# Leaving out twelve idle matmuls between y and the product of chunk 2

## The chip, the cores and the metric

The kernel runs on the eight cores of one Trainium2 chip. Each core works on its own 256 of the 2048 rows; all cores read the same weights, and no core waits for another. The time is in device microseconds, that of the slowest core.

## What is computed

x has 32 batches of 64 rows and 512 columns. Each batch picks one of 8 small matrices and one bias; y is their product with x plus the bias; a feed-forward layer with weights rounded to -s, 0 or s per group of 64 follows, and its result is added to x.

```python
def reference(x, itok_B_0_7, fside_8xS_0, L0_cond_weights, L0_ffn_W_fc, L0_ffn_W_proj):
    ...
        w = weights[subjects]
        b = bias[subjects]
        out = jnp.einsum('bct,bcd->bdt', x, w)
        out = out + b[:, :, None]
    ...
            wb = w.astype(jnp.bfloat16)
            wg = wb.reshape(-1, group_size)
            scale = jnp.clip(jnp.mean(jnp.abs(wg), axis=-1, keepdims=True), 1e-08, None)
            q = jnp.clip(jnp.round(wg / scale), -1.0, 1.0)
            qs = (q * scale).reshape(w.shape).astype(w.dtype)
    ...
        w1 = _ternary_weight(W_fc, GROUP)
        h = jnp.einsum('bsd,hd->bsh', x, w1)
        h = jnp.square(jax.nn.relu(h))
        hn = _rms_norm(h)
        w2 = _ternary_weight(W_proj, GROUP)
        return jnp.einsum('bsh,dh->bsd', hn, w2)
    x = x + _L0_ffn_ref(_L0_cond_ref(x, itok_B_0_7, L0_cond_weights, fside_8xS_0), L0_ffn_W_fc, L0_ffn_W_proj)
```

## The kernel before

The weights come as 13 chunks, 9 of W_fc (chunk 0 and 1 have 512 columns a partition, the others 1024) and 4 of W_proj (2048 columns). POOL issues their loads at the start, in order. The order on every engine is written out by hand, and semaphores tie the engines together.

Each chunk c takes this way:

- absolute(c) on VectorE (L407): w_abs from w_raw, after the chunk's load has landed and, from chunk 2 on, after means(c - 2).
- means(c) on TensorE (L627): four matmuls with block_mean give the mean of each group in mean_ps. It waits for absolute(c) and, since there is one mean_ps, for half(c - 1).
- half(c), shift(c) and difference(c) on VectorE (L413, L421, L429): half the scale out of mean_ps, a shifted copy of it, and w_diff.
- digit(c) on ScalarE (L292): a Tanh that makes -1, 0 or 1 of w_diff.
- scale(c) on VectorE (L437) and widen(c) on ScalarE (L299), or scale_direct(c) on VectorE alone (L444): the final weights in wt.
- first_product(c, i) on TensorE (L643): eight matmuls of 256 columns into z_ps, four with y_hi and four with y_lo. Chunk 0 and 1 have one such product, chunks 2 to 8 two. The chunks of W_proj go to projection(c, j) (L680) instead.

Before the products stands y: y_product (L696) and y_bias (L701) on TensorE, then y_hi on ScalarE and y_lo on VectorE. Behind them come relu, squares and the split of h into h_hi and h_lo, a sum of h over a DMA that adds, the norm, and the last sum with x.

idle(n) (L689) issues n matmuls of 512 columns of the zero tile warm into warm_ps, a bank that the projections overwrite later. They wait for nothing but the first, and nothing waits for them. 14 stand at the start of TensorE's program, before y_product(0), and 12 in four places between y and the product of chunk 2.

VectorE's order around the change is: absolute(2), y_low(0), half(2), y_low(1), absolute(3), scale_direct(1), half(3), shift(2), absolute(4), difference(2), shift(3), half(4), difference(3), absolute(5), scale(2), shift(4), half(5), absolute(6), difference(4).

Of the kernel before, what the change touches and what calls it, by code (L numbers as in the profile page):

```python
# [79 lines left out]
def build_adaln_ffn(nc, small, x, w_all, out):  # L80
# [10 lines left out]
    with ExitStack() as ctx:  # L91
# [157 lines left out]
        def wait_wt_free(eng, c):  # L249

            kind, q, _, _ = CHUNKS[c]
            if kind == "proj" and NQ + q >= W_BUFS:
                eng.wait_ge(z_mm, 4 * (NQ + q - W_BUFS + 1))
# [366 lines left out]
        def _(pe):  # L620
            def means(c):
                pe.wait_ge(abs_ready, c + 1)
                if c > 0:
                    pe.wait_ge(half_ready, c)
                n = width(c)
                for t in range(TILES):
                    mm = nc.tensor.matmul(mean_ps[:, 0:n], block_mean[:, :], tiled(part(w_abs, c))[:, t, :],  # L627
                                          start=(t == 0), stop=(t == TILES - 1))
                mm.then_inc(mean_mm, 1)

            def first_product(c, i):

                _, q, a, _ = CHUNKS[c]
                if i == 0:
                    wait_final(pe, c)
                    if q >= 2:
                        pe.wait_ge(relu_done, q - 1)
                j = a + i
                for t in range(TILES):
                    if c == 0 and t % 2 == 0:  # L640
                        pe.wait_ge(y_lo_ready, t // 2 + 1)
                    for y in (y_hi, y_lo):
                        mm = nc.tensor.matmul(z_ps[:, q % 2, j * ROWS:(j + 1) * ROWS], fc_stationary(q, j, t),  # L643
                                              y[:, t, :], start=(t == 0 and y is y_hi),
                                              stop=(t == TILES - 1 and y is y_lo))
                mm.then_inc(z_mm, 1)
# [40 lines left out]
            def idle(n):  # L687
                for _ in range(n):
                    nc.tensor.matmul(warm_ps, warm[:, 0:P], warm[:, :], start=True, stop=True)  # L689
# [9 lines left out]
            def y_bias(bank):  # L699
                for bias in (bias_hi, bias_lo):  # L700
                    mm = nc.tensor.matmul(y_ps[:, bank * 512:(bank + 1) * 512], ones8_r[:, :],  # L701
                                          bias[:, :, :].rearrange("n b c -> n (b c)").unsqueeze(1).to_broadcast(
                                              [N_SUBJ, 2, ROWS]), start=False, stop=(bias is bias_lo),
                                          skip_group_check=True)
                mm.then_inc(y_mm, 1)
# [10 lines left out]
            pe.wait_ge(bias_lo_ready, 1)  # L716
            y_bias(0)
            y_bias(1)
            idle(2)
            means(2)  # L720
            idle(5)
            means(3)
            first_product(0, 0)
            means(4)
            first_product(1, 0)
            idle(2)
            means(5)
            idle(3)
            means(6)
            first_product(2, 0)  # L730
            first_product(2, 1)
# [111 lines left out]
```

## Time and profile before

| | us |
|---|---|
| median of 3 runs | 65.39 (65.02 to 65.68) |
| profiled execution | 64.78 |
| its span on the slowest core (core 7) | 63.0 |
| spans of the 8 cores | 62.4 to 63.0 |
| TensorE matmuls busy | 53.7 (85% of the span) |
| VectorE busy | 50.4 (80%) |
| ScalarE busy | 43.3 (69%) |

PE is TensorE, PEld its weight loads, DVE VectorE, ACT ScalarE, SP SyncE. The span runs from the first to the last instruction of a core. PEclk is the granted clock of TensorE, where 1.00 stands for 2.4 GHz and 0.50 for 1.2 GHz; the records of it begin with a rise, and a stretch ahead of that rise is shown as 1.00 too, so there the pace of the matmuls tells the clock. A matmul's record includes the time until its result is out, so records of matmuls that follow each other overlap: the pace is the distance from start to start.

### The profile page before, as it was taken

The page shows a single profiled execution, that of the slowest core. Times are in us where ns is not written, and L with a number is a line of the kernel's source. Part 1 is how long each engine was busy: PE and PEld are TensorE (multiplying, and loading weights), DVE is VectorE, ACT ScalarE, POOL GpSimd, SP SyncE. Part 2 cuts the span into 40 slices and gives each one's busy share as a digit, 9 for nine tenths or more (in the row PEclk, how much of TensorE's full clock was granted, in tenths as well). Part 3 has the DMA queues.
Part 4 walks back from the last instruction along what each step waited for, and adds up shares of the span by engine and source line. Part 5 has one row for each costly group of instructions (what it writes and reads, how often), then busy time and mean ns, then how long its engine had stood idle before and what let it go on. Part 6 is the DMA issues. An engine that isn't in the chain of part 4 may idle for free.

```text
span 63.0 us, 941 instructions; the slowest of 8 cores (62.4 to 63.0 us)
## 1 busy us (share of the span) xinstructions
PE 53.7 (85%) x326; PEld 41.1 (65%) x326; DVE 50.4 (80%) x100; ACT 43.3 (69%) x49; POOL 9.5 (15%) x23
## 2 busy tenths in 40 slices
PE   2998099898998999989999969999999994999700
PEld 0332098238855999939799748975888893988300
DVE  4418988999999999999999999997499209993440
ACT  5606633900497999999999999999999997600000
POOL 3999970000000000000000000000005000004000
PEclk9999999999999999999999999999999999999998
DMA  0599999999999999999800000000001950000044
GB/s 0 86 285 174 140 176 159 151 174 142 164 152 180 187 169 172 193 169 159 156 16 0 0 0 10 0 0 0 5 0 31 206 96 0 0 0 0 0 165 168
DMA packets 2740, 6.12 MB, mean 97 GB/s; under 512 B 304, under 2 KB 560, under 8 KB 2736
## 3 DMA queue, kind: packets, MB, share of 16 engines
q0 software_dynamic: 2016, 4.72, 47.8%
q1 hardware_dynamic: 720, 1.35, 7.2%
q8 instruction: 2, 0.03, 0.2%
q14 instruction: 2, 0.02, 0.1%
HBM read 9.21 MB, written 0.52 MB: 155 GB/s over the span
## 4 chain that ended last, share of the span: by engine, by line
PE 28%; DVE 25%; issue 15%; DMA 14%; ACT 12%; DVEq 1%; ACTq 0%
PE z_ps L643 10%; DVE w_diff L429 8%; DMA h<-h 7%; PE acc_ps L680 7%; DMA small_sb<-small 7%; PE mean_ps L627 6%; ACT w_tern L292 3%; PE z_ps L696 3%; ACT h L324 3%; ACT wt L299 3%; DVE w_abs L407 3%; DVE w_tern L437 3%; DVE h_lo L461 2%; ACT h L313 2%; DVE wt L444 1%
## 5 line engine op out<-in xcount | busy, mean ns | idle before, releaser
L292 ACT ACTIVATE w_tern<-w_diff 128x1024 int16<-128x1024 bf16 (+2 forms) x13 | 16.3, 1251 | 5.7 <-DVE w_diff L429 5.6
L643 PE MATMUL z_ps<-y_hi,wt 128*128 128x256 f32 x64 | 16.5, 296 | 0.2 <-ACT wt L299 0.2
L643 PE MATMUL z_ps<-y_lo,wt 128*128 128x256 f32 x64 | 15.6, 282 | 0.0
L680 PE MATMUL acc_ps<-wt,h_hi 128*128 128x512 f32 x32 | 13.2, 412 | 1.5 <-DVE wt L444 0.9
L643 PEld LDWEIGHTS z_ps<-y_hi,wt 128*128 128x128 f32 x64 | 12.2, 190 | 1.1 <-ACT wt L299 0.7
L680 PE MATMUL acc_ps<-wt,h_lo 128*128 128x512 f32 x32 | 12.5, 392 | 0.0
L643 PEld LDWEIGHTS z_ps<-y_lo,wt 128*128 128x128 f32 x64 | 12.2, 191 | 0.1
L429 DVE TENSOR_TENSOR w_diff<-w_raw,w_off 128x1024 int16<-128x1024 int16 (+2 forms) x13 | 10.5, 808 | 0.1
L299 ACT CAST wt<-w_tern 128x1024 fp32r<-128x1024 bf16 (+1 forms) x8 | 9.6, 1200 | 0.8 <-DVE w_tern L437 0.7
L627 PE MATMUL mean_ps<-w_abs,block_mean 128*128 128x256 bf16 (+2 forms) x52 | 9.2, 299 | 1.0 <-DVE w_abs L407 0.9
L689 PE MATMUL acc_ps<-warm 128*128 128x512 bf16 x26 | 8.1, 453 | 1.2 <-DVE warm L464 1.2
L444 DVE TENSOR_TENSOR wt<-w_tern,w_half 128x512 fp32r<-128x512 int16 (+1 forms) x9 | 8.3, 922 | 0.0
L680 PEld LDWEIGHTS acc_ps<-wt,h_hi 128*128 128x128 f32 x32 | 6.0, 188 | 3.2 <-DVE wt L444 1.1
L270 POOL DMA_DIRECT2D w_raw<-w_all x13 | 7.2, 559 | 0.8 <-POOLq L820 0.8
L413 DVE TENSOR_SCALAR w_half<-mean_ps 128x256 bf16<-128x256 f32 (+2 forms) x13 | 6.3, 484 | 1.1 <-PE mean_ps L627 0.9
L627 PEld LDWEIGHTS mean_ps<-w_abs,block_mean 128*128 128x128 bf16 x52 | 4.0, 97 | 4.7 <-DVE w_abs L407 3.1
L437 DVE TENSOR_TENSOR w_tern<-w_tern,w_half 128x1024 bf16<-128x1024 int16 (+1 forms) x8 | 6.3, 786 | 1.0 <-ACT w_tern L292 0.9
L680 PEld LDWEIGHTS acc_ps<-wt,h_lo 128*128 128x128 f32 x32 | 6.0, 188 | 1.0
L281 POOL DMA_DIRECT2D h<-h x1 | 0.9, 892 | 38.2 <-ACT h L324 38.2
L407 DVE TENSOR_SCALAR w_abs<-w_raw 128x1024 int16<-128x1024 int16 (+2 forms) x13 | 6.3, 481 | 0.0
L689 PEld LDWEIGHTS acc_ps<-warm 128*128 128x128 bf16 x26 | 2.7, 112 | 4.8 <-issue 2.5
L461 DVE TENSOR_TENSOR h_lo<-h,h_hi 128x1024 fp32r<-128x1024 f32 x4 | 4.9, 1219 | 0.0
(53 smaller groups left out, 52.4 us busy)
## 6 DMA issues: line engine op xcount, KB each, us to landing
w_raw<-w_all POOLq DMA_DIRECT2D x4, 512.0 KB, 21.6
w_raw<-w_all POOLq DMA_DIRECT2D x7, 256.0 KB, 12.9
x_sb<-x SPq DMA_DIRECT2D x2, 256.0 KB, 5.2
h<-h POOLq DMA_DIRECT2D x1, 512.0 KB, 4.6
out<-x_sb SPq DMA_DIRECT2D x2, 256.0 KB, 2.1
small_sb<-small SPq DMA_DIRECT2D x1, 291.0 KB, 4.2
w_raw<-w_all POOLq DMA_DIRECT2D x2, 128.0 KB, 6.5
```

What stands on the lines that cost most here:

```text
L270: pool.dma_start(raw(c), w_all[P * first_column(c):P * (first_column(c) + columns(c))] .rearrange("(p n) -> p n", p=P)).then_inc(w_in[c], 16)
L292: nc.scalar.activation(part(w_tern, c).bitcast(I16), part(w_diff, c).bitcast(BF16), ACT.Tanh, scale=DIGIT_SCALE).then_inc(digit_ready, 1)
L299: nc.scalar.copy(final_of(c)[:, 0:n], part(w_tern, c)[:, 0:n]).then_inc(widened, 1)
L407: nc.vector.tensor_scalar(part(w_abs, c).bitcast(I16), raw(c).bitcast(I16), 0x7FFF, None, ALU.bitwise_and).then_inc(abs_ready, 1)
L413: nc.vector.tensor_scalar(w_half[:, c, 0:n], mean_ps[:, 0:n], HALF_FLOOR, None, ALU.max).then_inc(half_ready, 1)
L429: nc.vector.tensor_tensor(tiled(part(w_diff, c)), tiled(raw(c)).bitcast(I16), w_off[:, c % D_BUFS, 0:n].unsqueeze(1).to_broadcast([P, TILE ...
L437: nc.vector.tensor_tensor(t, t.bitcast(I16), half_of(c, n), ALU.mult).then_inc(scaled, 1)
L444: nc.vector.tensor_tensor(tiled(final_of(c))[:, n:, :], digits[:, n:, :], half_of(c, TILES - n), ALU.mult).then_inc(direct_ready, 1)
L627: mm = nc.tensor.matmul(mean_ps[:, 0:n], block_mean[:, :], tiled(part(w_abs, c))[:, t, :], start=(t == 0), stop=(t == TILES - 1))
L643: mm = nc.tensor.matmul(z_ps[:, q % 2, j * ROWS:(j + 1) * ROWS], fc_stationary(q, j, t), y[:, t, :], start=(t == 0 and y is y_hi), stop=(t ...
L680: mm = nc.tensor.matmul(acc_ps[:, m, :], h_part[:, q, j, rows], tiled(final_of(c))[:, j, :], start=(q == 0 and j == 0 and h_part is h_hi), ...
L689: nc.tensor.matmul(warm_ps, warm[:, 0:P], warm[:, :], start=True, stop=True)
```

## The change

The four calls of idle() between y_bias(1) and first_product(2, 0) are taken out of TensorE's program: 2 + 5 + 2 + 3 matmuls. The 14 at the start stay.

```diff
             y_bias(0)
             y_bias(1)
-            idle(2)
             means(2)
-            idle(5)
             means(3)
             first_product(0, 0)
             means(4)
             first_product(1, 0)
-            idle(2)
             means(5)
-            idle(3)
             means(6)
             first_product(2, 0)
             first_product(2, 1)
```

On TensorE, from the last bias product of y (L701) to the start of first_product(0, 0) (L643), the order was this; warm is the idle tile, mean_ps the four matmuls of a means(c), first means(2) and then means(3):

```order
L701 MATMUL z_ps<-bias_lo,ones_r 128x512
L689 MATMUL acc_ps<-warm 128x512 x2
L627 MATMUL mean_ps<-w_abs,block_mean 128x256 x4
L689 MATMUL acc_ps<-warm 128x512 x5
L627 MATMUL mean_ps<-w_abs,block_mean 128x256 x4
L643 MATMUL z_ps<-y_hi,wt 128x256
L643 MATMUL z_ps<-y_lo,wt 128x256
```

In the changed kernel the same place, where the eight matmuls are means(2) and means(3), reads:

```order
L701 MATMUL z_ps<-bias_hi,ones_r 128x512
L701 MATMUL z_ps<-bias_lo,ones_r 128x512
L627 MATMUL mean_ps<-w_abs,block_mean 128x256 x8
L643 MATMUL z_ps<-y_hi,wt 128x256
L643 MATMUL z_ps<-y_lo,wt 128x256
```

Seven idle matmuls are gone there, and means(2) and means(3) follow each other directly. The other five went in the same way from around means(5), between first_product(1, 0) and first_product(2, 0). Nothing else on TensorE and nothing on VectorE, ScalarE, POOL or SP moved.

## Rows read from the trace of the kernel before

**Rows 1.** First line of the page: the span and the cores' spans.

```profile
span 63.0 us, 941 instructions; the slowest of 8 cores (62.4 to 63.0 us)
```

**Rows 2.** Chain that ended last, in order of time: start us, us, what.

```profile
16.71 0.00 DVE w_half L413
...
20.14 1.06 ACT w_tern L292
```

**Rows 3.** Timeline of core 7, TensorE: start us, us, instruction, [idle before].

```profile
7.81 1.13 PE L696 MATMUL z_ps<-cond_w,x_sb 128*128 128x128 f32 x8 [1.82 <-ACT cond_w L348]
...
11.16 0.38 PE L701 MATMUL z_ps<-bias_lo,ones_r 8*128 8x512 f32 x1
...
12.37 0.61 PE L627 MATMUL mean_ps<-w_abs,block_mean 128*128 128x256 bf16 x4 [0.29 <-DVE w_abs L407]
12.82 1.24 PE L689 MATMUL acc_ps<-warm 128*128 128x512 bf16 x5
14.43 0.61 PE L627 MATMUL mean_ps<-w_abs,block_mean 128*128 128x256 bf16 x4 [0.37 <-DVE w_abs L407]
...
15.60 0.28 PE L643 MATMUL z_ps<-y_hi,wt 128*128 128x256 f32 x1
15.72 0.28 PE L643 MATMUL z_ps<-y_lo,wt 128*128 128x256 f32 x1
16.03 0.61 PE L627 MATMUL mean_ps<-w_abs,block_mean 128*128 128x256 bf16 x4
...
17.44 0.60 PE L689 MATMUL acc_ps<-warm 128*128 128x512 bf16 x2
18.10 0.61 PE L627 MATMUL mean_ps<-w_abs,block_mean 128*128 128x256 bf16 x4
...
19.56 0.61 PE L627 MATMUL mean_ps<-w_abs,block_mean 128*128 128x256 bf16 x4 [0.21 <-DVE w_abs L407]
```

**Rows 4.** The same timeline, VectorE: half(3), absolute(4), half(4), absolute(5).

```profile
15.08 0.42 DVE L413 TENSOR_SCALAR w_half<-mean_ps 128x256 bf16<-128x256 f32 x1
...
15.55 0.42 DVE L407 TENSOR_SCALAR w_abs<-w_raw 128x1024 int16<-128x1024 int16 x1
...
16.68 0.42 DVE L413 TENSOR_SCALAR w_half<-mean_ps 128x256 bf16<-128x256 f32 x1
...
17.62 0.42 DVE L407 TENSOR_SCALAR w_abs<-w_raw 128x1024 int16<-128x1024 int16 x1
```

**Rows 5.** All waits of VectorE over the span: us, times, longest.

```profile
DVE fold_sb L451 <- DMA h<-h: 2.6, 1, 2.6
DVE x_sb L616 <- PE acc_ps L680: 1.7, 1, 1.7
DVE itok_f L482 <- DMA small_sb<-small: 1.6, 1, 1.6
DVE row_f L468 <- POOL row_i L275: 0.9, 1, 0.9
DVE w_tern L437 <- ACT w_tern L292: 0.9, 1, 0.9
DVE w_half L413 <- PE mean_ps L627: 0.9, 3, 0.4
DVE warm L464 <- PEq L820: 0.9, 1, 0.9
```

**Rows 6.** Stretches, core 7 then core 0: length, PE busy, clock, DMA.

```profile
6.00:7.00 1.00, 0.00 (x0) 1.00 1.21 184
...
59.00:60.00 1.00, 0.38 (x2) 1.00 0.00 0
...
62.00:63.00 1.00, 0.00 (x0) 0.74 0.07 23
...
58.00:59.00 1.00, 0.91 (x5) 1.00 0.00 0
...
61.00:62.00 1.00, 0.00 (x0) 0.73 0.63 236
```

**Rows 7.** Idle matmuls: core 7 (min/median/max ns; first 14); core 0 (group; first 14).

```profile
L689 PE MATMUL acc_ps<-warm x26: 379/379/631, 1.2 to 19.0; 128*128 128x512 bf16 x26
1.20 4.79 PE L689 MATMUL acc_ps<-warm 128*128 128x512 bf16 x14 [1.20 <-DVE warm L464]
...
L689 PE MATMUL acc_ps<-warm 128*128 128x512 bf16 x12 | 5.3, 632 | 1.2 <-DVE warm L464 1.2
1.20 5.97 PE L689 MATMUL acc_ps<-warm 128*128 128x512 bf16 x14 [1.20 <-DVE warm L464]
```

## Prediction

> **What bounds the kernel now.** I read the page first. The span of the profiled execution is 63.0 us and its eight cores lie between 62.4 and 63.0 [rows 1]; that execution took 64.78 us, so 1.8 us lie outside the span. The median of the three runs shown, 65.39, is 0.61 above it. No engine is full: the last chain hands the work from VectorE to ScalarE to TensorE and back. So I read the chain of waits in order of time next, where the change lies: around 16.7 us it passes through w_half (VectorE, L413), and at 20.14 through a digit of ScalarE (w_tern, L292) [rows 2]. The reader is to see that the chunks are a relay: absolute(c) on VectorE, means(c) on TensorE, half(c), shift(c), difference(c) on VectorE, digit(c) on ScalarE, and so on to the products.
>
> The timeline gives the relay's slack. means(3) runs 14.43 to 15.04 on TensorE, half(3) starts at 15.08; means(4) runs 16.03 to 16.64, half(4) starts at 16.68 [rows 3, 4]. In both places VectorE takes the mean 0.04 us after it exists. Whatever makes means(4) later makes half(4) later by the same time, and behind half(4) in VectorE's fixed order stand difference(3), absolute(5), scale(2) and all the rest. VectorE's waits in the whole trace are short, and none of them is for a weight load [rows 5]: nothing that lands at a fixed time would take up a delay.
>
> **The change, part by part.** Twelve matmuls of 512 columns go, in four places: 2 before means(2), 5 before means(3), 2 before means(5), 3 before means(6). No other engine's program changes, no DMA moves, and no wait is added or dropped.
>
> Taken as work, they cost nothing now. Each waits for nothing and fills time in which TensorE waits for an absolute() of VectorE: TensorE still stands idle 0.29 us before means(2), 0.37 before means(3), 0.21 before means(6), each ended by w_abs [rows 3]. Only means(5) has no such idle time: its two idle matmuls end at 18.04 (17.44 + 0.60), and absolute(5) ends at 18.04 too (17.62 + 0.42) [rows 3, 4]. means(5) starts 0.06 us after that, and means(4) started 0.06 after its absolute (15.97 to 16.03), with no idle matmul in front. So the hold is 0.00 to 0.01 us, and the direct gain of the whole change is **0.0 us**, bounded by 0.01.
>
> Taken as activity, they are what keeps TensorE from standing still. Between the end of y's last bias product (11.16 + 0.38 = 11.54) and means(3) at 14.43 lie 2.89 us. Before, TensorE is busy in all but 0.66 of it (0.29 + 0.37). After, it does only means(2) there, 0.61 us, with pauses of 0.83 us (11.54 to 12.37) and 1.45 us (12.98 to 14.43) [rows 3]. The question is whether the granted clock falls from 2.4 to 1.2 GHz for that.
>
> The trace has a row on either side. Kept: on core 7 TensorE ran the 14 first matmuls until 5.99 and then nothing until 7.81, 1.82 us in one piece, and the granted clock stayed at 1.00 [rows 3, 6, 7]. Fell: at the end of the kernel. On core 0 the last matmul ends at 58.91 and the mean clock of 61 to 62 is 0.73, which is 0.46 us at full and 0.54 at half speed: it fell at 61.46, 2.55 us after the last matmul. On core 7 the last ends at 59.38 and the mean clock of 62 to 63 is 0.74, so it fell at 62.48, 3.10 us after [rows 6]. The changed stretch lies between: no single pause is as long as the 1.82 us that were kept, but 2.28 us of 2.89 are idle, and in the kept stretch solid work stood on both sides of the one pause, here 0.61 us of work stands between two. I take it as nearer to the tails: in the 2.89 us before its fall core 0 had worked from 58.57 to 58.91, 0.34 us; in the 2.89 us before 7.81 core 7 had worked from 4.92 to 5.99, 1.07 us, and kept its clock; the change leaves 0.61 us, nearer to the first. So I take **the clock falls**.
>
> The Trainium skill has rules on both sides here, in "TensorE: Matmul & The Clock Gate". Its section "Why this matters for your kernels" asks only that no idle gap between bursts of matmuls exceed about 3 us; by it the clock stays and the time is that of before. Core 0's fall after 2.55 us already came sooner than that rule. Its section "A second HAM failure mode: psum-queue depth-cycling" reports a kernel whose many short pauses made the clock go up and down; by it, this change costs what the next paragraphs work out. No row of this kernel has a fall between bursts, so the trace does not decide between the two.
>
> What a fall costs. *When:* counted from y's last product as on core 7, at 11.54 + 3.10 = 14.64 us; as on core 0, at 14.09. I take 14.64. *Pace:* an idle matmul of 512 columns comes every 0.215 us warm, (1.24 - 0.379) / 4 in the five of 12.82, and every 0.424 us cold, (5.3 - 0.632) / 11 on core 0 before its rise [rows 3, 7]. So work doubles. For 256 columns no row at the low clock exists: a product's matmul comes every 0.12 us now (15.60 to 15.72 [rows 3]); cold I bound it by 0.212 (half of 0.424) and 0.24 (twice 0.12). One means is 4 x 256 columns: 0.43 us of streaming, 0.85 cold.
>
> Step by step to half(4), on core 7:
> means(3) is half through at 14.64, and its other 0.21 us doubles: +0.21, so half(3) comes at 15.29 instead of 15.08.
> first_product(0, 0), eight matmuls: 0.96 us become 1.70 to 1.92: +0.74 to +0.96. TensorE now is done with it at 15.84 and waits for absolute(4) until 16.03 [rows 3], so 0.19 of that is hidden.
> means(4): +0.42.
> Sum: 0.21 + 0.74 - 0.19 + 0.42 = 1.18 to 1.40. I take **+1.3 us**, the middle: half(4) at 17.98 instead of 16.68.
>
> Behind it, nothing gives that back. difference(3) follows half(4) directly, and digit(3) on ScalarE needs it; absolute(5) comes 1.3 later, at 19.34, so means(5) and half(5) do too. first_product(1, 0), still partly cold, ends by about 18.9 and hides before that. How long it stays cold: on core 7 the start's 14 matmuls took 4.79 us, of which (4.41 - 13 x 0.215) / 0.21 = 7.7 spacings were cold, so the rise came after 3.3 us of solid work [rows 7]. From 14.64 that is 17.94, and TensorE works without pause until then. After it all three engines are late by the same 1.3 us.
>
> **Sum:** 64.78 + 0.0 + 1.3 = 66.1 us against the profiled execution's own time; on the median it would be 65.39 + 1.3 = 66.7. I forecast between the two, **66.4 us**.
>
> Bounds of the term. If means(2) puts off the fall to as late as 12.98 + 3.10 = 16.08, the products of chunk 0 stay warm, means(4) costs +0.42, first_product(1, 0) and part of means(5) are cold: half(5) is about +0.8 late. At 14.09 all of means(3) is cold and the sum is up to 1.6. Nor need the core that falls be the slowest: on one of 62.4 us, 1.3 would show as 0.7. So +0.7 to +1.6, which is 65.5 us (on 64.78) to 67.0 (on 65.39).
>
> **The rivals.**
> *Kept.* Two pauses with work between them are not one long pause: if the longest single pause decides, 1.45 us is less than the 1.82 us that were kept [rows 3, 6], and the clock stays at 1.00. Then the change does nothing: the time is 64.8 (the profiled execution) to 65.7 (the slowest run shown), middle 65.4. Against it: in the kept stretch several microseconds of unbroken matmuls came right before the pause. The 3 us rule of the Trainium skill named above would give this case too.
> *Cold for longer, or twice.* On core 0 none of the 14 first matmuls came at the short spacing (5.97 us for 14, which is 13 x 0.424 and a last one of 0.46), so the rise there took about 5.5 us of work [rows 7]. From 14.64 that is until 20.1: first_product(1, 0) then ends at about 19.7, after absolute(5), and means(5) and means(6) are cold too: about +0.8 more, 2.1 in all. A second fall in the pauses that open around means(5) and means(6) would cost about the same. Time 66.9 to 67.5.
> *Faster.* The idle matmuls stand in TensorE's queue ahead of the means, and could hold them. That decides from 0.65 us on (1%); the rows give at most 0.01, at means(5) only. Time 64.8.
>
> **How the numbers follow.** About 1% (0.65 us) is what a measurement of this kernel can tell from no change. Fall once: 0.65. Kept: 0.22. Longer or twice: 0.10. Faster: 0.03. The range 65.3 to 67.4 leaves out half of "kept", the faster case and the top of the longer one, under 0.2 together; the likeliest case's own range is 65.5 to 67.0. Slower by over 1% (above 66.04): 0.10 and all but 0.06 of 0.65, so 0.69. Within 1%: 0.22 + 0.06 = 0.28. Faster: 0.03.
>
> **What the changed profile would show.** The granted clock drops to 0.50 for some 3 us on several cores, beginning between 13.5 and 16 us; the matmuls of first_product(0, 0) come every 0.21 to 0.24 us instead of 0.12 there; half(4) starts about 1.3 us later against the end of y, and digit(3), the digit at 20.14 and the end move by the same. Wrong would be: a clock of 1.00 throughout; a fall whose delay VectorE or ScalarE takes up by 30 us; means that start sooner after their w_abs than 0.05 us.

## Result and the profile after

The changed kernel takes 66.66 us (median of five executions, 66.55 to 67.33) against 65.39 (65.02 to 65.68). The ratio is 1.0178, with a 95% interval of 1.0125 to 1.0230: slower, by 1.3 to 2.3%. Ratios here and below are made of undisturbed executions alone, so they are not always the quotient of the two medians.

The profiled execution took 66.66 us with a span of 64.9. Against that of before (64.78 and 63.0 [rows 1]) both are 1.9 us longer. First the page: its span line, and the granted clock in 40 slices of 1.62 us.

```profile
span 64.9 us, 917 instructions; the slowest of 8 cores (63.9 to 64.9 us)
...
PEclk9999999975556999999999999999999999999999
```

The page of before has no digit under 9 in that row until its last slice. Here five slices from 13 us on are low. All eight cores show it, in their mean clocks (span of each core, and mean granted clock):

```profile
core 0: 64.7 us, clock 0.945
core 1: 64.8 us, clock 0.942
core 2: 64.5 us, clock 0.947
core 3: 64.0 us, clock 0.973
core 4: 63.9 us, clock 0.973
core 5: 64.7 us, clock 0.947
core 6: 64.9 us, clock 0.947
core 7: 64.4 us, clock 0.945
```

There are two lengths of it: cores 3 and 4 lost half as much clock as the others, and they are the two shortest. On core 6, the slowest, the stretches of 1 us (length, PE busy and matmuls, granted clock, DMA share and GB/s) are:

```profile
13.00:14.00 1.00, 0.08 (x1) 0.82 0.88 145
14.00:15.00 1.00, 0.46 (x3) 0.50 1.10 164
...
19.00:20.00 1.00, 1.00 (x7) 0.50 0.99 162
20.00:21.00 1.00, 0.66 (x4) 0.77 1.02 172
```

A mean of 0.82 is 0.64 us at 1.00 and 0.36 at 0.50, so the clock fell to 1.2 GHz at 13.64; by the same working (0.46 us at 0.50 in the last stretch) it rose at 20.46. On core 4 the stretches 13 to 14 and 17 to 18 give a fall at 13.62 and a rise at 17.04:

```profile
13.00:14.00 1.00, 0.00 (x0) 0.81 1.10 180
...
17.00:18.00 1.00, 1.00 (x10) 0.98 0.90 135
```

The timeline of TensorE on core 6 answers to [rows 3]; the last row of y's bias comes first:

```profile
11.21 0.39 PE L701 MATMUL z_ps<-bias_lo,ones_r 8*128 8x512 f32 x1
12.47 0.61 PE L627 MATMUL mean_ps<-w_abs,block_mean 128*128 128x256 bf16 x4 [0.87 <-DVE w_abs L407]
14.54 1.03 PE L627 MATMUL mean_ps<-w_abs,block_mean 128*128 128x256 bf16 x4 [1.45 <-DVE w_abs L407]
...
16.65 0.41 PE L643 MATMUL z_ps<-y_hi,wt 128*128 128x256 f32 x1
16.86 0.41 PE L643 MATMUL z_ps<-y_lo,wt 128*128 128x256 f32 x1
17.08 1.08 PE L627 MATMUL mean_ps<-w_abs,block_mean 128*128 128x256 bf16 x4
...
19.66 1.00 PE L627 MATMUL mean_ps<-w_abs,block_mean 128*128 128x256 bf16 x4
```

The pauses are those forecast, 0.87 and 1.45 us. At the low clock a means takes 1.03 us instead of 0.61, and a product's matmul comes every 0.21 us instead of 0.12. VectorE, answering to [rows 4], now stands idle for half(3), half(4) and half(5), each ended by a means:

```profile
15.61 0.42 DVE L413 TENSOR_SCALAR w_half<-mean_ps 128x256 bf16<-128x256 f32 x1 [0.53 <-PE mean_ps L627]
...
18.19 0.42 DVE L413 TENSOR_SCALAR w_half<-mean_ps 128x256 bf16<-128x256 f32 x1 [0.95 <-PE mean_ps L627]
...
20.70 0.42 DVE L413 TENSOR_SCALAR w_half<-mean_ps 128x256 bf16<-128x256 f32 x1 [0.41 <-PE mean_ps L627]
```

Those add up to 1.89 us, and so VectorE's waits for means grew from 0.9 us in all [rows 5] to 2.7:

```profile
DVE w_half L413 <- PE mean_ps L627: 2.7, 6, 1.0
```

The chain in order of time (start, us, what) shows the same: from 14.54 to 20.68 it stays on TensorE, where before it alternated. The digit of chunk 4 follows 1.95 us later than in [rows 2] (20.14):

```profile
14.54 1.03 PE mean_ps L627 x4
15.57 1.71 PE z_ps L643 x8
17.27 0.88 PE mean_ps L627 x4
18.15 1.71 PE z_ps L643 x8
19.86 0.82 PE mean_ps L627 x4
...
22.09 1.06 ACT w_tern L292
```

### The profile page after: what moved, and what is told of

The parts are those of the page before. It is cut to its first block, busy times and chain, and to the rows that moved or that the text cites. A ratio compares the mean times of both kernels' runs of the same rounds, so it can differ in the third digit from the quotient of the medians.

```text
span 64.9 us, 917 instructions; the slowest of 8 cores (63.9 to 64.9 us)
## 1 busy us (share of the span) xinstructions
PE 54.5 (84%) x314; PEld 42.4 (65%) x314; DVE 50.5 (78%) x100; ACT 43.3 (67%) x49; POOL 9.6 (15%) x23
## 4 chain that ended last, share of the span: by engine, by line
DVE 23%; PE 22%; DMA 18%; issue 18%; ACT 14%; DVEq 1%; POOLq 0%
DMA w_raw<-w_all 11%; DMA h<-h 7%; PE acc_ps L680 7%; ACT w_tern L292 6%; PE mean_ps L627 6%; DVE w_diff L429 6%; PE z_ps L643 5%; DVE w_abs L407 4%; ACT h L313 3%; DVE wt L444 3%; ACT h L324 3%; DVE w_tern L437 2%; DVE w_half L413 2%; DVE h_lo L461 2%; ACT wt L299 1%
## 5 line engine op out<-in xcount | busy, mean ns | idle before, releaser
L643 PE MATMUL z_ps<-y_hi,wt 128*128 128x256 f32 x64 | 18.0, 315 | 0.2 <-ACT wt L299 0.2
L643 PE MATMUL z_ps<-y_lo,wt 128*128 128x256 f32 x64 | 17.0, 299 | 0.0
L643 PEld LDWEIGHTS z_ps<-y_hi,wt 128*128 128x128 f32 x64 | 13.3, 208 | 1.2 <-ACT wt L299 0.7
L627 PE MATMUL mean_ps<-w_abs,block_mean 128*128 128x256 bf16 (+2 forms) x52 | 10.5, 332 | 4.0 <-DVE w_abs L407 4.0
L643 PEld LDWEIGHTS z_ps<-y_lo,wt 128*128 128x128 f32 x64 | 13.3, 208 | 0.1
L689 PE MATMUL acc_ps<-warm 128*128 128x512 bf16 x14 | 5.9, 617 | 1.2 <-DVE warm L464 1.2
L689 PEld LDWEIGHTS acc_ps<-warm 128*128 128x128 bf16 x14 | 2.0, 146 | 4.5 <-issue 3.3
```

## Experiments

The edits name the four places in order: idle matmuls before means(2), means(3), means(5) and means(6). Before has 2, 5, 2, 3; the changed kernel 0, 0, 0, 0. "Low cores" are those of the profiled execution whose clock fell between 11 and 16 us. "Low in all" counts the cores with a mean clock under 0.98 over all executions behind the ratio. No core of these lies between 0.974 and 0.982, and in each profiled execution the cores under 0.98 are those that fell between 11 and 16 us. The kernel of before has 1 of 152 by this count, the changed kernel of the result 30 of 32.

| Kernel | idle matmuls | ratio to before, 95% interval | profiled us | low cores | low in all |
|---|---|---|---|---|---|
| last five out | 2, 5, 0, 0 | 1.0002 (0.9943 to 1.0062) | 65.76 | 1 | 1 of 64 |
| first seven out | 0, 0, 2, 3 | 1.0168 (1.0041 to 1.0296) | 67.19 | 8 | 24 of 24 |
| only the five | 0, 5, 0, 0 | 1.0101 (1.0057 to 1.0144) | 66.18 | 3 | 26 of 72 |
| only the two | 2, 0, 0, 0 | 1.0149 (1.0073 to 1.0224) | 66.21 | 5 | 15 of 24 |
| eight rows | 2, 5, 2, 3 of 8 rows | 1.0236 (1.0114 to 1.0358) | 67.18 | 8 | 22 of 24 |
| doubled | 4, 10, 4, 6 | 1.0240 (1.0142 to 1.0338) | 66.17 | 0 | 0 of 32 |
| three and six | 3, 6, 0, 0 | 0.9987 (0.9943 to 1.0031) | 65.01 | 0 | 0 of 56 |
| changed, again | 0, 0, 0, 0 | 1.0192 (1.0132 to 1.0253) | 66.25 | 6 | 28 of 32 |

### Which of the four places

Last five out:

```diff
             first_product(1, 0)
-            idle(2)
             means(5)
-            idle(3)
             means(6)
```

> Only the 5 idle matmuls around means(5) and means(6) are left out; the 7 before means(2) and means(3) stay. Theory (the clock falls in the pauses between y and means(3)): those pauses stay filled, so the granted clock stays at 1.00 through 11 to 20 us on nearly all cores, half(4) comes where it came before, and the time is that of before, 65.1 to 65.7 us. Rival (the pauses around means(5) and means(6) are what makes the clock fall or stay low): 66.2 us or more, with a stretch at 0.50 that begins after 17 us.

The ratio is 1.0002: the theory holds, and the later five buy nothing that can be measured. One core did fall, though, with all seven of the first idle matmuls in place: core 6, which was the slowest. Its stretches put the fall at 12.38 (0.69 is 0.38 us at 1.00), and its timeline shows what the idle matmuls do at the low clock:

```profile
12.00:13.00 1.00, 0.68 (x4) 0.69 1.01 178
...
13.99 1.49 PE L689 MATMUL acc_ps<-warm 128*128 128x512 bf16 x3 [0.22 <-DVE w_half L413]
...
15.27 0.86 PE L627 MATMUL mean_ps<-w_abs,block_mean 128*128 128x256 bf16 x4
...
16.16 0.42 DVE L413 TENSOR_SCALAR w_half<-mean_ps 128x256 bf16<-128x256 f32 x1 [0.83 <-PE mean_ps L627]
```

The last three idle matmuls end at 15.48 with their output, and means(3) starts behind them without a pause, although absolute(3) had ended at 14.73 (14.31 + 0.42): once the clock is down, they hold the means instead of filling its wait, and VectorE stands idle 0.83 us.

First seven out is the mirror image, and the changed kernel ran again in the second set for comparison:

```diff
             y_bias(1)
-            idle(2)
             means(2)
-            idle(5)
             means(3)
```

> Only the 7 idle matmuls before means(2) and means(3) are left out; the 5 around means(5) and means(6) stay. Theory: the clock falls between 11.5 and 14 us as in the changed kernel, products of chunk 0 and 1 come every 0.21 us, and the time is 66.3 to 66.8 us; the 5 that stay can at most shorten the low stretch, or hold means(5) by some tenths while they run at the low clock. Rival (the later five carry the effect): 65.1 to 65.7 us and a clock of 1.00.

The ratio of 1.0168 lies with those of the changed kernel (1.0178 and 1.0192), and all eight cores fell. With last five out at 1.0002, this puts the loss on the seven before means(2) and means(3), as far as the wide interval (1.0041 to 1.0296) can tell.

Only the five, and only the two, were to tell whether one long pause or all that TensorE does there decides:

```diff
-            idle(2)
             means(2)
             idle(5)
             means(3)
             ...
-            idle(2)
             means(5)
-            idle(3)
             means(6)
```

> Of the twelve only the 5 before means(3) stay. Here the longest pause between y and means(3) is 0.83 us and the idle time there about 1.2 us of 2.9, in place of 2.3 in the changed kernel and 0.66 before. If what TensorE does over the whole stretch decides, fewer cores fall than in the changed kernel and the time is between, 65.3 to 66.2 us. If the 2 before means(2) are needed as well, it is as the changed kernel, 66.5. If the 1.45 us pause alone made the clock fall, it is as before, 65.1 to 65.7, with a clock of 1.00 on all cores.

```diff
             idle(2)
             means(2)
-            idle(5)
             means(3)
             ...
-            idle(2)
             means(5)
-            idle(3)
             means(6)
```

> Of the twelve only the 2 before means(2) stay; the 1.45 us pause before means(3) is open as in the changed kernel. Theory (what TensorE does over the whole stretch decides the fall): 0.4 us more work than the changed kernel, still far less than before: most cores fall at 12 to 15 us, for about 3.4 us rather than 6.8, and the time is 66.1 to 66.8 us. Rival (the 5 before means(3) do nothing, the pause right behind y decides): the time of before, 65.1 to 65.7 us, clock 1.00.

Both are in between. With the five, no pause longer than 0.9 us is left there, and still three of eight cores fell (0, 4 and 6, each at a mean clock of 0.970 to 0.973), with a ratio of 1.0101. With the two, the 1.45 us pause is open and five fell. The fewer of the seven stay, the more cores fall: by the last column 1 of 64 with seven, 26 of 72 with the five, 15 of 24 with the two and 58 of 64 with none (the changed kernel in both sets of runs). The longest pause does not decide alone, as it is 1.45 us with the two and with none. Whether the two alone are faster than none (1.0149 against 1.0192) these intervals do not tell.

The five do one thing more. On core 0 the clock fell at 12.42, when means(2) had just started, and the five ran at the low clock:

```profile
12.40 1.04 PE L627 MATMUL mean_ps<-w_abs,block_mean 128*128 128x256 bf16 x4 [0.88 <-DVE w_abs L407]
13.22 1.49 PE L689 MATMUL acc_ps<-warm 128*128 128x512 bf16 x3
```

It rose again at 15.82, after 3.4 us. Of the 26 low cores of this kernel none has a mean clock under 0.966, so none shows the 6.8 us that six cores of the changed kernel's profile had (0.942 to 0.947).

### Occupied, or working

```diff
-            def idle(n):
+            def idle(n, rows=P):
                 for _ in range(n):
-                    nc.tensor.matmul(warm_ps, warm[:, 0:P], warm[:, :], start=True, stop=True)
+                    nc.tensor.matmul(warm_ps, warm[0:rows, 0:P], warm[0:rows, :], start=True, stop=True)
...
-            idle(5)
+            idle(5, 8)
```

and the same for the other three places.

> All twelve idle matmuls stay where they are and as long as they are, but each uses 8 of the 128 rows of the array instead of 128. If TensorE only has to be occupied, the time and the clock are those of before: 65.1 to 65.7 us. If the amount of work in the array matters for the clock, it falls as in the changed kernel, the products of chunk 0 come every 0.21 us, and the time is 66.4 us or more: at the low clock five idle matmuls last about 2.1 us and the two about 0.85, longer than the pauses they fill, so they hold means(3) by some 0.5 us on top, 66.5 to 67.3.

The second reading holds. TensorE is as occupied as before (on core 5, which fell only at 15.32, the five last 1.25 us), and the clock falls on all eight cores. This is core 2, where it fell at 11.96 and rose at 18.78, first two of its stretches, then its timeline with the five idle matmuls of eight rows:

```profile
12.00:13.00 1.00, 0.93 (x4) 0.50 1.05 186
...
18.00:19.00 1.00, 1.00 (x8) 0.61 1.03 184
...
13.04 2.31 PE L689 MATMUL acc_ps<-warm 8*128 8x512 bf16 x5
15.28 1.03 PE L627 MATMUL mean_ps<-w_abs,block_mean 128*128 128x256 bf16 x4
```

They last 2.31 us instead of 1.24 and hold means(3), as in the core of last five out: from the end of y it ends after 5.12 us, against 4.28 on core 2 of the changed kernel, which fell at 11.50. The hold comes on top of the fall. The ratio is 1.0236 against 1.0168 to 1.0192 without the matmuls, but these intervals overlap.

### What an idle matmul costs

```diff
-            idle(2)
+            idle(4)
             means(2)
-            idle(5)
+            idle(10)
             means(3)
             ...
-            idle(2)
+            idle(4)
             means(5)
-            idle(3)
+            idle(6)
             means(6)
```

> Twice as many idle matmuls in each place: 4, 10, 4, 6. Theory of the hold (an idle matmul costs nothing until it outlasts the wait that it fills): ten take 2.15 us where 1.6 are free before means(3), so it comes 0.5 us late; four before means(5) and six before means(6) outlast theirs by 0.2 and 0.3 us, and half(5) and half(6) come late by part of that. The clock stays at 1.00 on all cores. 65.7 to 66.4 us. Rival (idle matmuls hold nothing, and more of them only keep the clock safer): 64.8 to 65.4 us.

No core fell, and the kernel is 2.4% slower: here the slow clock plays no part. TensorE's timeline on core 7, and VectorE's wait for the means:

```profile
13.09 2.32 PE L689 MATMUL acc_ps<-warm 128*128 128x512 bf16 x10
15.24 0.60 PE L627 MATMUL mean_ps<-w_abs,block_mean 128*128 128x256 bf16 x4
...
15.88 0.42 DVE L413 TENSOR_SCALAR w_half<-mean_ps 128x256 bf16<-128x256 f32 x1 [0.64 <-PE mean_ps L627]
```

absolute(3) ended at 14.65 (14.23 + 0.42), so ten hold means(3) for 0.59 us. From the end of y the end of means(6) is 1.05 us later than on core 7 before (9.68 against 8.63): the matmuls before means(5) and means(6) hold too, and together this is the upper end of what was expected. The profiled execution, 66.17, lay in the expected range, but the others were longer, and 2.4% of 65.4 is 1.6 us. The hold is not all of that. In the four executions 1.9 to 2.9 us lie outside the longest span, against 1.7 to 1.9 in those of the other kernels; where this comes from is open. So the kernel of before stood between two losses, too few matmuls and too many.

Three and six was meant to beat both:

```diff
-            idle(2)
+            idle(3)
             means(2)
-            idle(5)
+            idle(6)
             means(3)
             ...
-            idle(2)
             means(5)
-            idle(3)
             means(6)
```

> 3 idle matmuls before means(2) and 6 before means(3), none around means(5) and means(6). Three end at about 12.1 us and w_abs at 12.3, six at 14.1 and w_abs at 14.4, so nothing is held at the high clock. If the single cores that still fall near 12.4 us with 2 and 5 do so because TensorE does too little there, fewer fall, and the time is 0.1 to 0.4 us under that of before. If those falls come from y itself, the time is that of before, and a core that falls is held longer by the extra idle matmuls.

Nothing is held and no core fell in the profiled execution, but 0.9987 (0.9943 to 1.0031) is the time of before. Whether fewer cores fall is not to be told either: of every execution of that set, those not behind the ratio too, 3 of 13 of before and 1 of 10 of this kernel have a core under 0.98. The 0.1 to 0.4 us hoped for did not come or is too small to be seen, and no version here beats the kernel of before.

### The price of a fall within one execution

> The changed kernel again, beside the others on one chip. 66.5 to 67.3 us. In each execution the cores sort by how long their clock is low: a core that stays at 1.00 has the span of before (62.4 to 63.5 us), one that is low for about 3.4 us is some 1.0 to 1.3 us longer, one that is low for about 6.8 us some 1.8 to 2.2 us longer. If something else than the clock costs the time, cores at 1.00 are longer than in the kernel before too.

Here, in one execution of one program, some cores fell and some did not:

```profile
core 0: 64.5 us, clock 0.947
core 1: 62.8 us, clock 1.000
core 2: 63.7 us, clock 0.963
core 3: 63.0 us, clock 0.968
core 4: 63.5 us, clock 0.969
core 5: 63.0 us, clock 1.000
core 6: 64.2 us, clock 0.943
core 7: 64.5 us, clock 0.942
```

Cores 1 and 5 ran the changed program, pauses and all, at a clock of 1.00, and took 62.8 and 63.0 us, as before. On core 1 TensorE did nothing from 13 to 14 us and kept its clock:

```profile
13.00:14.00 1.00, 0.00 (x0) 1.00 1.01 154
```

The spans alone price a fall too low, since they hold one thing more: the end of y lies between 10.77 us (core 3) and 11.53 (core 5). Counted from there, means(6) ends after 8.63 us on cores 1 and 5, exactly as on core 7 before. On cores 2, 3 and 4, near 0.966, it ends 0.75 to 1.12 us later, and on cores 0, 6 and 7, near 0.945, 1.57 to 1.88 us later. The rest of the span, from means(6) to the end, is the same on all eight within 0.3 us (42.7 to 43.0, and 42.8 to 43.0 before). So leaving the matmuls out costs nothing by itself; the clock is the whole of it. The expected sizes (1.0 to 1.3 and 1.8 to 2.2) were a little high.

On core 4 the fall came only at 15.22 (a mean of 0.61 is 0.22 us at 1.00), when TensorE was busy again:

```profile
14.00:15.00 1.00, 0.76 (x7) 1.00 1.02 162
15.00:16.00 1.00, 1.00 (x8) 0.61 1.18 186
```

The 0.76 us of work in the stretch ahead of it, the first after the pause, still ran at 2.4 GHz.

## Why the prediction came out as it did

The direction and the time hold: 66.4 forecast, 66.66 measured, inside the range. Two of the steps do not. Step by step:

*No direct gain.* Shown: last five out is 1.0002, and two cores at full clock took, from the end of y, the time of before.

*The clock falls.* Shown, on all cores of the profiled execution. The Trainium skill's advice on gaps in "TensorE: Matmul & The Clock Gate", section "Why this matters for your kernels" (none over about 3 us), would have kept it: here it fell with no pause over 1.45 us, and in the kernel with only the five with none over 0.9. The measurement decides against that figure for this kernel. The same page's section "A second HAM failure mode: psum-queue depth-cycling", that frequent short pauses do it, agrees with these runs in that the pauses are short; here they are two, and the clock fell once and rose once.

*When: 14.64, counted from y's last product.* This step failed. On core 6 the fall came at 13.64, 2.0 us after y's last product (11.21 + 0.39 = 11.60). On core 2 it came while y had barely ended: the stretch below has a mean of 0.75, a fall at 11.50, 0.1 us after its y ended at 11.39 (11.01 + 0.38).

```profile
11.00:12.00 1.00, 0.39 (x2) 0.75 0.96 139
```

The delay that I took from the kernel's tail is not a fixed one: in the two profiles of the changed kernel the fall comes 0.1 us (core 2 above) to 3.9 us after the end of y (core 4 of the second, 15.22 - 11.29). One difference to the tail is that full matmuls run to the end there, while ahead of this stretch stand y's bias products. These use 8 rows, as the idle matmuls did that kept no clock. That y's bias products count for little in the same way is an inference; a y with more rows was not tried, and what sets the moment of the fall stays open.

*Pace.* Right: 0.21 us a product's matmul, the lower bound; a means +0.42.

*Step by step to half(4): +1.3.* Measured from the end of y, half(4) comes at 18.19 - 11.60 = 6.59 us on core 6 and came at 16.68 - 11.54 = 5.14 before: +1.45. At the end of means(3) the delay was +0.47 (3.97 against 3.50 us), where I had +0.21: all of it ran at the low clock and not half. Behind it came +0.99, near the lower end of the 0.97 to 1.19 of my terms.

*Cold for 3.3 us, and nothing more behind half(4).* This step failed too on the slowest core, and it carries the largest error: the clock stayed low for 6.8 us (13.64 to 20.46), so means(5) was slow as well and VectorE waited another 0.41 us for half(5). Cores 3 and 4 had the short stretch, 3.4 us on core 4, as forecast. That is the rival "cold for longer", to which I gave 0.10; in each of the five executions of the changed kernel the slowest core had a mean clock of 0.935 to 0.947, the long stretch. The term measured +1.9, where I had 1.3 for the likeliest case, with 0.7 to 1.6 as its bounds, and 2.1 for the rival.

The two misses hang together. In all profiles of this case together 39 cores fell between 11 and 16 us, and each stayed low for 3.4 or for 6.8 us. 18 cores fell 0.9 us or more before means(3) started and had nothing between but means(2), or idle matmuls of 8 rows; all have 6.8 us. 17 fell 0.7 us before that start at the earliest, most of them later, and 4 had idle matmuls of 128 rows to do; all have 3.4 us. My fall at 14.64 lay behind the start of means(3) (14.43), so the short stretch went with it. Why there are these two lengths the runs do not show.

*Nothing gives it back.* Shown: from the end of y, means(5) ends after 19.66 + 1.00 - 11.60 = 9.06 us on core 6 and ended after 18.10 + 0.61 - 11.54 = 7.17 before [rows 3], +1.89; the digit of chunk 4 is 1.95 later and the span 1.9 longer.

*The sum.* On the profiled execution's own time the forecast was 66.1 and 66.66 came, 0.6 short, which is the term above. On the median of before it was 66.7, and that is met, but with a term that was too small by 0.6, so in part by luck. The two forecasts differ because the profiled execution of before was 0.61 us under its median, and the median moved by 1.27 only, less than the long fall costs one core. The core that falls longest need not be the one whose y ends last. In the first profile it was (core 6, 11.60). In the second, the last to end y was core 5 (11.53), which did not fall, and the slowest two, cores 0 and 7, had ended y at 11.21 and 11.33. That this accounts for the whole of the difference is not shown, as the other executions left no trace.

## What to carry to other kernels

A matmul that computes nothing can be worth its place: look at what stands between bursts on TensorE, add up what it does over the whole stretch, and do not look at the longest pause only, and see which engine takes the next result without slack. Fill such a wait to just under its length, with matmuls of full rows; twice as many in all four places cost 2.4%, and none at all 1.8%. Where TensorE feeds a relay that has no slack, a slow clock for a few microseconds moves the end by all that it delays there.

## What was not expected of the hardware

- Matmuls of 8 rows, as long as those of 128, did not keep the clock: in the profiled execution eight of eight cores fell.
- The low stretch has two lengths in the same program, 3.4 us and 6.8 us on two cores of one execution. Idle matmuls of 128 rows behind the fall went with the short one on all four cores that had them; those of 8 rows did not, on five. And the cores of one execution differ in whether they fall at all (two of eight stayed at 1.00 in the changed kernel's second profile).
- The fall can come when TensorE is already busy again (15.22 on core 4 above), and even with the seven idle matmuls in place a core fell in one profile, at 12.38, which cost it the hold as well.
